# Graph layer with mixture of experts: the experts' scatters add into one row per node, in a chain

### What is the reference?

```python
def _L0_ffn_ref(x, gate_w, gate_b, W1, b1, W2, b2):
    logits = xf @ gate_w + gate_b                    # xf: [6250, 256], 8 experts
    probs = jax.nn.softmax(logits, axis=-1)
    top2_vals, top2_idx = jax.lax.top_k(probs, 2)
    cw = jnp.zeros((N, Ee), dtype=xf.dtype).at[jnp.arange(N)[:, None], top2_idx].add(top2_vals)
    def step(acc, params):
        w1, bb1, w2, bb2, we = params
        h = jax.nn.gelu(xf @ w1 + bb1, approximate=False)
        return (acc + we[:, None] * (h @ w2 + bb2), None)
    ...
x = x + _L0_gnn_ref(xn, ...) + _L0_mix_ref(xn[None], ...)[0]
x = x + _L0_ffn_ref(_layernorm(x, axis=-1)[None], ...)[0]
```

### What does the change do?

`y_d` has one row per node (and 128 spare ones, one for each partition, for slots' empty places). The rows of x, `acc`, are stored into it once the routing is known. Each scatter adds its 128 rows to the rows that are there, and starts only when the scatter before it has landed. At the end `y_d` is copied to `out` from memory to memory; the loads, the additions on VectorE and the stores from SBUF are gone.

```diff
-        y_d = dram("y_d", [2 * NP, D])
+        y_d = dram("y_d", [NP + P, D])
...
-            eng.memset(no_row[:, D + NE:], 2.0 * NP).then_inc(no_row_made, 1)
+            eng.iota(spare_i.bitcast(I32), pattern=[[0, NE]], base=NP, channel_multiplier=1).then_inc(spare_named, 1)
+            eng.wait_ge(spare_named, 1)
+            eng.tensor_copy(no_row[:, D + NE:], spare_i.bitcast(I32)).then_inc(no_row_made, 1)
...
             eng.wait_ge(routed, 1)
+            eng.dma_start(rows_as_tiles(y_d[0:NP, :]), acc).then_inc(prefilled, 16)
+            eng.dma_start(y_d[NP:NP + P, :], acc[:, 0]).then_inc(prefilled, 16)
             for e in range(NE):
...
-            pairs = y_d[0:2 * NP, :].rearrange("(t p w) c -> p t (w c)", p=P, w=2)
-            rows = out[0:(NT - 1) * P, :].rearrange("(t p) c -> p t c", p=P)
-            for m in range(MACROS):
-                if m >= 2:
-                    eng.wait_ge(added, m - 1)
-                eng.dma_start(yy[m % 2], pairs[:, m * MACRO:(m + 1) * MACRO, :]).then_inc(yy_in[m % 2], 16)
-                if m:
-                    eng.wait_ge(added, m)
-                    eng.dma_start(rows[:, (m - 1) * MACRO:m * MACRO, :], acc[:, (m - 1) * MACRO:m * MACRO, :])\
-                       .then_inc(out_done, 16)
...
+            whole = N // 16 * 16
+            eng.dma_start(out[0:whole, :].rearrange("(a b) c -> a (b c)", b=30),
+                          y_d[0:whole, :].rearrange("(a b) c -> a (b c)", b=30)).then_inc(out_done, 16)
+            eng.dma_start(out[whole:N, :], y_d[whole:N, :]).then_inc(out_done, 16)
+            eng.wait_ge(out_done, 32)
...
             def turn(s, b, u):
                 hold(eng, y_ready, s + 1, passed)
                 hold(eng, y_at_ready, s + 1, passed)
+                if seen(s):
+                    hold(eng, y_out[(b + 3) % 4], 16 * (u + (b > 0)), passed)
                 eng.indirect_dma_start(y_d, bass.IndirectOffsetOnAxis(y_at[b].bitcast(I32), 0), ys[b], None,
-                                       bounds_check=2 * NP - 1, oob_is_err=False).then_inc(y_out[b], 16)
-
+                                       compute_op=ALU.add).then_inc(y_out[b], 16)
+
+            hold(eng, prefilled, 32, passed)
             drive_slots(eng, turn, SLOTS)
...
-            eng.scalar_tensor_tensor(xs[:, :, D + NE:], nodes, 2.0, two, ALU.mult, ALU.add)
+            eng.tensor_copy(xs[:, :, D + NE:], nodes)
...
-            for m in range(MACROS):
-                eng.wait_ge(yy_in[m % 2], 16 * (m // 2 + 1))
-                rows = acc[:, m * MACRO:(m + 1) * MACRO, :]
-                eng.tensor_tensor(rows, rows, yy[m % 2][:, :, 0:D], ALU.add).then_inc(first_added, 1)
-                eng.wait_ge(first_added, m + 1)
-                eng.tensor_tensor(rows, rows, yy[m % 2][:, :, D:], ALU.add).then_inc(added, 1)
```

More of the change, by code:

```diff
@@ L581, in edges_and_mix @@
     m_st6, m_mom, m_std, m_rstd, m_off = carve(6), carve(2), carve(1), carve(1), carve(1)
-    no_row = carve(XROW)
+    no_row, spare_i = carve(XROW), carve(NE)
     SG = G * H
@@ L599, in edges_and_mix @@
     part_out = [sem(f"part_out{b}") for b in range(2)]
-    no_row_made, slots_out = sem("no_row_made"), sem("slots_emptied")
+    no_row_made, slots_out, spare_named = sem("no_row_made"), sem("slots_emptied"), sem("spare_named")
     mx_in, mx_xs_in, mx_stored = sem("mx_in"), sem("mx_xs_in"), sem("mx_stored")
@@ L1368, in experts @@
     send_at = [sends(2) for _ in range(4)]
-    results = Carve(carve.arena, NE * KD * HD)
-    yy = [results(MACRO, 2 * D) for _ in range(2)]
     work = Carve(carve.arena, end)
@@ L1397, in experts @@
         "xT_ps", "xT_sb", "w1_ready", "h_ps", "hid_ready", "y_ps", "y_sum", "y_ready", "y_at"))
-    yy_in = [sem(f"yy_in{b}") for b in range(2)]
-    first_added, added = sem("first_added"), sem("added")
-    out_done = sem("out_done")
+    out_done, prefilled = sem("out_done"), sem("y_prefilled")
     T, L = psum[0:2], psum[2:4]
```

### What did one profiled run look like?

The page is one execution under the profiler, slowest core; times in us unless marked ns, Lnnn a source line. Parts: engine busy times, 40 slices in busy tenths (PEclk is TensorE's granted clock), DMA queues, the critical chain, the costliest instruction groups (busy, mean ns, idle before and its releaser), DMA issues. The chain is left out here.

```text
span 3444.3 us, 52301 instructions
## 1 busy us (share of the span) xinstructions
PE 2625.0 (76%) x12692; PEld 2044.7 (59%) x12693; DVE 2539.1 (74%) x5371; ACT 1281.1 (37%) x2908; POOL 2016.1 (59%) x2072
## 2 busy tenths in 40 slices
PE   6999588888888889888888888988610070399992
PEld 2444466677667677777677676776400060399991
DVE  5888588888888888888888888888735761244444
ACT  3555044444444444444444444444200120144440
POOL 1222677777777777777777777777514407433330
PEclk8999799999999999999999999999855555699996
DMA  7444789999988999998988999999714304322226
GB/s 197 134 135 135 245 268 280 289 279 282 285 273 273 278 276 285 285 286 275 282 272 272 280 288 282 277 285 282 211 42 131 107 0 174 119 71 70 71 72 235
DMA packets 391631, 738.91 MB, mean 215 GB/s; under 512 B 55215, under 2 KB 274011, under 8 KB 378156
## 3 DMA queue, kind: packets, MB, share of 16 engines
q1 hardware_dynamic: 249356, 352.63, 35.2%
q0 software_dynamic: 120928, 365.60, 32.2%
q10 hardware_dynamic: 21312, 20.29, 1.8%
HBM read 528.29 MB, written 211.02 MB: 215 GB/s over the span
## 5 line engine op out<-in xcount | busy, mean ns | idle before, releaser
L716 POOL DMA_INDIRECT arena<-q_d,arena x832 | 804.0, 966 | 253.4 <-issue 244.6
L714 POOL DMA_INDIRECT arena<-kv_d,arena x832 | 803.0, 965 | 254.6 <-issue 240.6
L793 PE MATMUL banks<-arena 128*128 128x256 f32 x3328 | 792.2, 390 | 48.5 <-DMA arena<-in_edge_cols 30.2
L793 PEld LDWEIGHTS banks<-arena 128*128 128x128 f32 x3328 | 648.9, 198 | 144.7 <-issue 23.6
L819 PE MATMUL banks<-arena 128*128 128x273 f32 x1664 | 516.9, 440 | 45.6 <-ACT arena L926 30.9
L926 ACT ACTIVATE arena<-banks 128x273 f32<-128x273 f32 x832 | 321.5, 398 | 264.7 <-PE banks L819 247.0
L819 PEld LDWEIGHTS banks<-arena 128*128 128x128 f32 x1664 | 301.2, 205 | 198.4 <-ACT arena L926 143.9
L1048 DVE TENSOR_TENSOR arena<-arena,banks 128x1024 f32<-128x1024 f32 x208 | 252.7, 1215 | 146.7 <-DMA arena<-q_d,arena 138.2
L1534 POOL DMA_INDIRECT y_d<-arena x105 | 127.8, 1217 | 279.1 <-DVE arena L1845 201.8
L349 PE MATMUL banks<-arena 128*128 128x512 f32 x588 | 267.5, 605 | 12.8 <-issue 5.8
L1050 DVE TENSOR_TENSOR banks<-arena,banks 128x1024 f32<-128x1024 f32 x208 | 255.5, 1228 | 7.2
(11 more groups left out here) (263 smaller groups left out, 4035.3 us busy)
## 6 DMA issues: line engine op xcount, KB each, us to landing
part_d<-arena SPq DMA_DIRECT2D x104, 1092.0 KB, 8.6
arena<-in_edge_cols SPq DMA_DIRECT2D x104, 1024.0 KB
slot_d<-arena SPq DMA_DIRECT2D x105, 136.0 KB
arena<-slot_d SPq DMA_DIRECT2D x105, 136.0 KB
arena<-kv_d,arena POOLq DMA_INDIRECT x832
arena<-q_d,arena POOLq DMA_INDIRECT x832
kv_d<-arena SPq DMA_DIRECT2D x49, 256.0 KB, 2.0
arena<-y_d SPq DMA_DIRECT2D x7, 1792.0 KB, 10.4
```

The source lines that it names most:

```text
L714: eng.indirect_dma_start(kv[b][:, t], None, kv_d, bass.IndirectOffsetOnAxis(src_c[b][:, t:t + 1].bitcast(I32), 0)).then_inc(done, 16)
L716: eng.indirect_dma_start(q[b][:, t], None, q_d, bass.IndirectOffsetOnAxis(dst_c[b][:, t:t + 1].bitcast(I32), 0)).then_inc(done, 16)
L793: mm = eng.matmul(E_ps[h][:, t * D:(t + 1) * D], ea[b][:, c, e:e + P], we[:, c], start=c == 0, stop=c == KD - 1)
```

### How fast was the old version?

| | |
|---|---|
| time, median of 3 runs | 3440.77 us (3437.43 to 3444.68) |
| the profiled execution | 3446.13 us |
| its span | 3444.3 us |
| busy share of the span: TensorE, VectorE, ScalarE, GpSimd | 76%, 74%, 37%, 59% |
| DMA, all of the span | 738.91 MB, mean 215 GB/s |

### What happened to the run time?

Change in run time: +2.0%.

The changed kernel takes 3509.44 us (median; 3507.05 to 3512.14) against 3442.43 us before: ratio 1.0197, 95% interval 1.0179 to 1.0215. It is about 2% slower. The profiled executions differ by 3510.4 - 3444.3 = 66.1 us of span.

What follows compares the result with a forecast made beforehand. The prediction took TensorE to bound the slots before, and the chain of adding scatters, at about 4.3 us each, after. Sum: 3440.8 - 30 (end) + 60 (chain) + 10 (prefill), about 3480 us; range 3415 to 3580 us.

Steps and rivals of the forecast that it cites:

- largest term: Slots: adding and waiting make the scatter period about 4.3 us; 105 times 0.6 us, 60 us lost, all on the path.
- TensorE bounds the slots before: While the experts run: TensorE is the limit, busy 394.96 us of 405, one scatter each 3.71 us.
- a chain of plain scatters would just hide under it: Slots: chained plain scatters would come every 3.0 to 3.5 us, just inside TensorE's 3.71 us.
- The price of the addition: Slots: each scatter also reads the row and adds, costing 0.5 to 1.8 us more, likeliest 1.
- The end: After the slots: one 6.4 MB memory copy of 30 to 36 us replaces 64 us, giving back about 30 us.
- The prefill: Stretch from 2850 to 2975 us: storing 6.4 MB holds up scatters and weight loads by perhaps 10 us.
- The way that the prediction left open to a faster kernel: Slots: addition under 0.4 us, chain hidden under TensorE's 3.71 us, about 3418 us; chance of faster 0.28.

### Why the prediction came out right in its direction, with its largest term mis-sized

**The main cause.** Each scatter now adds into memory and waits for the landing of the one before. An adding scatter lands 4.1 us after its start (a plain one 2.6), and some 0.77 us lie between landing and next start, so one comes each 4.88 us, while TensorE needs only 3.73 us per slot. Over 105 slots that is 122 us more (397.7 to 519.9 us, from the first matmul of the slots to the start of the last scatter). It reaches TensorE through the four buffers: VectorE waited 229 us for landings to free them, and TensorE was busy 384 us of 460 instead of 395 of 405. The runs show that it takes both halves: with the wait kept but plain scatters, the period was 3.73 us and the kernel took 3399.3 us; with the addition kept but no wait, and two rows per node, 3.71 us and 3386.5 us. With both it takes 3509.4 us. With neither, the scatters keep the 3.71 us of before, and the kernel takes 3404.3 us.

**That TensorE bounds the slots before, and that a chain of plain scatters would just hide under it: held.** The prediction put the period of such a chain at 3.0 to 3.5 us. With plain scatters and the wait kept, they landed in 2.6 us, one came each 3.73 us, and TensorE was busy 300 us of 300, so the chain did hide. Its last two scatters, with no work of TensorE's left to wait for, came 3.2 us apart.

**The price of the addition was mis-sized, and with it the largest term of the sum.** The prediction put it at 1 us, within 0.5 to 1.8, a period of about 4.3 us and a loss of 60 us. Measured: 1.5 us of landing (4.1 less 2.6), inside those bounds, on top of about 2.6 + 0.77 = 3.4 us for the plain chain; together 4.9 us, and 122 us lost, twice the term. Because TensorE's 3.73 us stands as a floor, the loss per slot is only the part above it: 0.57 us were forecast (60 us over 105 slots) and 1.15 came. An error of some half a microsecond in a landing doubled the term. Why an addition lands later, the traces show in part: GpSimd works 1.79 us instead of 1.18 on one, and with no wait in either kernel the adding scatters' packets take 30.2% of the DMA engines' time instead of 9.3% for the same bytes. How the 1.5 us divide between the two was not measured. The Trainium skill, "Collectives: The Full Stack", section "The bandwidth ceiling: the fold count and why AG ≠ RS ≠ AR", says of a reduce-scatter that it is slower not for the cycles of the addition but because the addition needs two source reads, one descriptor each; the threefold packets here (11535 against 3840) point the same way, though they are more than twice.

**Why the wait is there.** The two experts of a node add into the same row. The Trainium skill, "DMA: Bandwidth & Descriptors", section "Rules for kernel authors", says that another write landing between an accumulate's read and its write is lost, and tells one to wait for the earlier DMA's semaphore. No run here shows such a loss; the kernels run without the wait gave each of the two its own row.

**The end was worth 39 us and not 30.** Before, 12.8 MB (two rows per node) were loaded in seven pieces and added, and 6.4 MB stored, in 64 us. The prediction put the copy in memory at 30 to 36 us, from the 165 to 245 GB/s that it read off one of the old loads. It landed in 21.8 us, 6.4 MB / 21.8 us = 294 GB/s, and the span ended 23.6 us after its issue. A row on record gave this nearly: over the whole old end, from 3380 to 3444 us, the DMA engines moved 301 GB/s, and 6.4 MB at that rate are 21 us.

**The prefill cost 1 us and not 10.** This store of x's rows into `y_d` moves 6.4 MB before the weights are loaded and takes 23.2 us to land, but from the routing to the first matmul of the slots there were 136.9 us against 135.7. From 2820 to 2860 us the scatters into `slot_d` landed in 6.8 us instead of 2.5. All 98 of them still took 126.2 us from the first start to the last, against 125.0 before, and they, with the last load of biases behind them, set the end of that stretch.

**The edge stage was no term of the sum, and gave 18 us.** Its gathers follow each other closely on GpSimd, 1664 of them. Half of them took 946 ns or less instead of 960; together they kept GpSimd busy 1587.8 us instead of 1607.0, 19 us less, and the routing was done 18.2 us earlier. In the kernels with two rows per node and no wait, one edit, the adding form of the later scatter, switched it: 960 ns and 3404.3 us without, 946 ns and 3386.5 us with it (the kernel before took 5.6 us more beside the first of these than beside the second, so about 12 of the 18 us are clear of that). Declaring `y_d` twice as long did nothing (3507.1 us). Why the form of an instruction in a later stage goes with the time of these was not found.

So the 3480 us of the forecast and the 3509.4 us measured differ by a chain 62 us dearer than thought, less 9 at the end, 9 at the prefill and 18 in the edge stage: 62 - 36 = 26 us, with 3 more from run to run and rounding. The way that the prediction left open to a faster kernel, an addition below 0.4 us that hides, failed at 1.5 us. That the total came within 30 us is partly luck: the largest term was half of what it should have been, and three misses the other way made up for 36 of its 62 us. Without them the time would have been about 3545 us, inside the range of 3415 to 3580 us but far from the 3480.

### What carries over to other kernels?

Before a transfer is made to wait for the one ahead, add up the landing and the time from there to the next start, and hold the sum against the period of the engine that bounds the loop: below it the chain was free (about 3.4 us under 3.73), above it the difference was paid in every turn (4.88 us over 3.73). An addition inside a scatter lengthened exactly the landing, so here adding and chaining were cheap one by one and dear together: an addition that nobody waited for left the slots at 386.2 us against 385.8. And price a new copy by the rate of the whole stretch that it replaces (301 GB/s), not by one transfer in it (165): the copy ran at 294 GB/s and needs no compute engine.

### What did the runs show of the hardware that was not expected?

- An indirect DMA with addition of 128 rows of 1 KB landed 4.1 us after its start, a plain one 2.6 us; GpSimd worked 1.79 us on it instead of 1.18. Without the wait, the adding scatters' packets took 30.2% of the 16 DMA engines' time instead of 9.3% (81 scatters in 300 us of the slots, 10 MB in each kernel).
- From a landing to the start of the next indirect DMA that waited for it GpSimd took about 0.76 us, 0.50 of them in one piece in which it waited for nothing that the profile shows.
- A copy from memory to memory of 6.4 MB in rows of 30 KB landed in 21.8 us, 294 GB/s.
- The same gathers took 946 ns each (median) in the three programs whose later scatter adds, 960 in the two whose scatter is plain and has its bounds given, and 953 in the one that is plain without bounds. The cause stays open; that it follows the form of the later scatter, and not the size of the array in memory, is what the runs show.
